# A language-model tower on one core: another order in the mixture-of-experts half, another layer norm in it, and a router matmul of 128 rows

## Chip, core and metric

The kernel runs on one core of a Trainium2 chip. A time is the device time of one execution in microseconds; here three executions of the kernel before took 739.32 to 740.76 us, median 740.33. A separate execution was profiled; all durations below come from it.

## The reference

The input is 128 sequences of 128 token ids. The network has three parts, all in float32 (cut to what is computed):

```python
# 1. position embedding over a graph of equal tokens
A  = where(equal tokens, lower triangle, neither is 0), columns normalised
pe = emb_table[position]; pe = pe / norm(pe, axis=1)
h  = A_in^T-weighted sum of (pe @ W_in.T) + b_oah          # [128, 128, 64]
# 2. attention, 4 heads of 64
h  = h + softmax(q k^T / 8) v @ w_out.T + b_out            # q, k, v from layernorm(h)
# 3. mixture of experts: 8 experts, the best 2 weighted by softmax
x  = layernorm(layernorm(h)) * gamma + beta                # the inner one and the experts' own, folded into one in the kernel
w_full = softmax of the two largest of (x @ Wr + br), 0 for the other six
for e in range(8):
    y += (gelu(x @ W1[e] + b1[e]) @ W2[e] + b2[e]) * w_full[..., e]
h  = h + y
```

## The kernel before

The 128 sequences are worked in 32 groups of four (`GB = 4`). A tile has the 128 tokens of a sequence on the partitions; a group's residual is 128 x 4 x 64, and all of it stays on chip in `resid`. The program is written engine by engine: each engine has its own list of instructions in a fixed order, and semaphores order them against each other. There is no scheduler; what stands first in an engine's list runs first, and a wait blocks everything behind it.

There are two sweeps over the groups. In the first, `step(k)` embeds group k, makes keys and values of group k − 1 and does the attention of groups k − 2 and k − 3. In the second, `expert_step(k)` does the experts. `sweeps` runs steps 0 to 34 of the first and then steps 2 to 34 of the second, the middle ones of each in a loop of two steps.

In the second sweep, for a group g:

- its layer norm: DVE sums the rows (`ln_sum`), POOL subtracts the mean and squares (`squares`), DVE sums the squares and makes the variance, POOL takes the power −1/2 (`inverse_deviation`), DVE multiplies (`ln_normalise`). This is spread over step g. POOL also adds the output bias of attention to the residual of the next group (`add_output_bias`).
- PE turns the normalised rows (`turn_x`), ACT scales and shifts them into `xT` (`scale_x`), DVE splits `xT` into a high part `xhi` and a low part `xlo`. PE multiplies `xT` by the router's weights (`logits`): step g + 1.
- routing on DVE: a dozen small instructions from the logits to the two hot masks, of which the first five run in step g + 1 and the others in step g + 2. ACT takes a tanh of the gap, POOL makes the weights `wfull` in five small operations, PE turns them (line 663), ACT copies them, PE multiplies the second biases by them (line 666).
- first layer, step g + 2: four calls of `first_layer`, each with two experts on the two halves of PE's rows, in three passes (high by high, high by low, low by high) over two PSUM banks. ACT applies Gelu to each bank.
- second layer, step g + 3: four sequences, each with 16 matmuls of 64 columns (line 654). DVE multiplies by the weights (`mix`) and sums over the experts (`mix_sum`). SP stores the group.

PSUM has two banks each for `psS` and `psT`, which hold scores and turned probabilities in the first sweep and first layers in the second, for `psO` (heads, second layers) and `psM` (all the rest: turned rows and weights in one, logits in the other).

In the order of before, PE's step has one first layer, one second layer, in turn, four times, with `turn_x` after the second first layer and the logits after the third second layer. Group 0's norm, turning, scaling, splitting and logits, and group 1's norm, stand in steps 32 and 33 of the attention sweep, between attention's instructions. The lines that write the main tiles are, before: 485 scores, 494 turned probabilities, 507 heads, 519 turned rows, 531 logits, 635 first layer, 705 exponentials, 713 copies of turned probabilities, 722 `xT`, 778 Gelu, 858 maxima, 868 heads divided, 939 `mix`, 949 `mix_sum`, 988 and 992 `xhi` and `xlo`.

Of the kernel before, what the change touches and what calls it, by code (L numbers as in the profile page):

```python
# [30 lines left out]
ALU = mybir.AluOpType  # L31
# [6 lines left out]
GB = 4  # L38
# [27 lines left out]
def build_program(nc, x, x_pad, emb_ext, w_in_t, b_oah, w_qkv, w_out_t, b_out, gamma, beta, w_r, b_r,  # L66
                  w1, b1_t, w2, b2, out):
    with ExitStack() as ctx:
# [9 lines left out]
        def ring(name, shape, dt=F32, n=2):  # L78
# [46 lines left out]
        wr_f = sb("wr_f", [C, E])  # L125
# [15 lines left out]
        hsum = ring("hsum", [T, GB])  # L141
        nmean = ring("nmean", [T, GB])
        xc = ring("xc", [T, GB, C])
        sq = ring("sq", [T, GB, C])
        vsum = ring("vsum", [T, GB])
# [61 lines left out]
        s_b2z, s_w_in_zero = sem("b2z"), sem("w_in_zero")  # L207
# [12 lines left out]
        (b_hsum, b_nmean, b_xc, b_sq, b_vsum, b_var, b_rstd, b_xn, bpe_d, b_xT, b_xhi, b_xs) = (  # L220
            sem(f"b_{n}") for n in ("hsum", "nmean", "xc", "sq", "vsum", "var", "rstd", "xn", "pe_d", "xT", "xhi", "xs"))
# [16 lines left out]
        LOOP_B = (4, 30)  # L238
        HALVES = (0, 64)
        FFN_LOADED = 16 * (10 + GB)  # L240
# [79 lines left out]
        def _(pool):  # L320
# [9 lines left out]
            pool.memset(b2_diag[:], 0.0).then_inc(s_b2z, 1)  # L330

# [32 lines left out]
            def squares(k, par):  # L364

                if at(k, 0):
                    pool.wait_ge(s_xn, NG)
                pool.wait_ge(b_nmean, k + 1)
                ge(pool, b_xn, k - 1)
                pool.tensor_tensor(xc[par][:], resid[:, bass.ds(k * GB, GB), :],  # L370
                                   nmean[par][:].unsqueeze(2).broadcast_to([T, GB, C]), ALU.add).then_inc(b_xc, 1)
                ge(pool, b_vsum, k - 1)
                pool.wait_ge(b_xc, k + 1)
                pool.tensor_tensor(sq[par][:], xc[par][:], xc[par][:], ALU.mult).then_inc(b_sq, 1)

            def add_output_bias(k):
                dst = resid[:, bass.ds(k * GB + GB, GB), :]
                pool.tensor_tensor(dst, dst, b_out_bc[:].unsqueeze(1).broadcast_to([T, GB, C]), ALU.add).then_inc(b_biased, 1)

            def inverse_deviation(k, par):  # L380
                pool.wait_ge(b_var, k + 1)
# [819 lines left out]
```

## Time and profile before

| what | value |
|---|---|
| median of three executions | 740.33 us (739.32 to 740.76) |
| the profiled execution | 740.13 us, of which span 738.4 us |
| PE busy | 689.6 us, 93% |
| PE's weight loads | 514.6 us, 70% |
| DVE busy | 617.3 us, 84% |
| ACT busy | 480.5 us, 65% |
| POOL busy | 302.4 us, 41% |
| 371 to 411 us, between the two sweeps | PE 32.25 of 40.00 us, mean granted clock .78 |

The span is the time from the first to the last instruction; the rest of an execution's time lies around it. The granted clock is the share of 2.4 GHz that PE was given; the lower of its two levels is 1.2 GHz. PE's matmuls are pipelined and their ends are modelled, so what an instruction costs is the distance from its start to the start of the next. A float32 matmul is recorded twice. DMA engines are busy for 5% or less of most of the span.

### The profile page before, as it was taken

How to read it: one execution, taken by the hardware profiler on the slowest of the kernel's cores; microseconds unless marked ns; L12 is line 12 of the kernel's file. 1: busy time of each engine (PE TensorE's matmuls, PEld its weight loads, DVE VectorE, ACT ScalarE, POOL GpSimd, SP SyncE). 2: the span in 40 equal slices, each digit the busy share in tenths (PEclk: the TensorE clock that was granted, in tenths of full speed). 3: DMA queues.
4: the chain of work that ended last, by engine and by line, in shares of the span. 5: the costliest groups of instructions: out<-in, count | busy, mean ns of one | idle time of the engine just before them, and what ended most of it. 6: DMA issues, size and time to landing. Idle time of an engine off the chain costs nothing.

```text
span 738.4 us, 28399 instructions
## 1 busy us (share of the span) xinstructions
PE 689.6 (93%) x9601; PEld 514.6 (70%) x9601; DVE 617.3 (84%) x2015; ACT 480.5 (65%) x1155; POOL 302.4 (41%) x570
## 2 busy tenths in 40 slices
PE   1689999999999999999987999999999999999997
PEld 0466776776776776776765677777777777777775
DVE  2468888888888888888765699999999999999987
ACT  0078788788887887887885455655556555565552
POOL 1245344344344344344366244444444334444320
PEclk9999999999999999999996799999999999999999
DMA  5211111111111111111000000000000000000001
GB/s 116 63 44 45 42 42 44 38 44 45 36 44 45 36 44 44 36 44 30 3 1 1 10 10 14 14 14 14 7 14 14 14 12 10 14 14 14 9 16 24
DMA packets 45330, 20.77 MB, mean 28 GB/s; under 512 B 40530, under 2 KB 41170, under 8 KB 45298
## 3 DMA queue, kind: packets, MB, share of 16 engines
q1 hardware_dynamic: 42914, 19.67, 10.6%
q10 hardware_dynamic: 2336, 0.54, 0.4%
q8 instruction: 19, 0.31, 0.2%
q0 software_dynamic: 48, 0.13, 0.1%
q14 instruction: 13, 0.11, 0.0%
HBM read 16.04 MB, written 4.29 MB: 28 GB/s over the span
## 4 chain that ended last, share of the span: by engine, by line
PE 76%; DVE 7%; issue 6%; ACT 6%; POOL 3%; DMA 1%; SPq 1%; DVEq 0%; ACTq 0%; POOLq 0%
PE psO L654 18%; PE psT L635 8%; PE psT L494 8%; PE psS L635 8%; PE psS L485 7%; ACT prob L705 5%; PE psO L507 5%; PE psM L575 4%; PE psM L531 4%; PE psM L666 3%; DVE nmax L858 3%; PE psM L519 3%; PE psM L555 2%; PE psM L564 2%; DVE xn L1055 2%
## 5 line engine op out<-in xcount | busy, mean ns | idle before, releaser
L654 PEld LDWEIGHTS psO<-w_sb,hT 128*64 128x64 f32 x4096 | 130.5, 138 | 40.4 <-issue 25.8
L705 ACT ACTIVATE prob<-psS,nmax 128x128 f32<-128x128 f32 x512 | 139.5, 383 | 22.5 <-DVE nmax L858 22.5
L654 PE MATMUL psO<-w_sb,hT 128*64 128x64 f32 x4096 | 148.1, 226 | 0.3 <-DVE prod L939 0.3
L778 ACT ACTIVATE hT<-psT,b_sb 128x512 f32<-128x512 f32 x128 | 87.2, 682 | 82.7 <-PE psT L635 82.7
L778 ACT ACTIVATE hT<-psS,b_sb 128x512 f32<-128x512 f32 x128 | 81.1, 684 | 59.4 <-PE psS L635 59.2
L858 DVE TENSOR_REDUCE nmax<-psS 128x4 f32<-128x512 f32 x128 | 86.5, 678 | 14.5 <-PE psS L485 14.5
L507 PE MATMUL psO<-u,probT 128*64 128x65 f32 x2048 | 88.1, 228 | 9.9 <-ACT probT L713 5.5
L949 DVE TENSOR_REDUCE yout<-prod 128x64 f32<-128x576 f32 x128 | 95.7, 748 | 1.4
L507 PEld LDWEIGHTS psO<-u,probT 128*64 128x64 f32 x2048 | 71.6, 138 | 32.7 <-issue 18.2
L939 DVE TENSOR_TENSOR prod<-psO,wfull 128x512 f32<-128x512 f32 x128 | 87.9, 687 | 3.5 <-PE psO L654 3.5
L713 ACT COPY probT<-psT 128x512 f32<-128x512 f32 x128 | 78.2, 613 | 16.1 <-PE psT L494 15.9
L494 PE MATMUL psT<-ident,prob 128*128 128x128 f32 x512 | 77.3, 284 | 7.0 <-ACT prob L705 3.7
L494 PEld LDWEIGHTS psT<-ident,prob 128*128 128x128 f32 x512 | 54.2, 141 | 32.6 <-ACT prob L705 20.0
L370 POOL TENSOR_TENSOR xc<-resid,nmean 128x256 f32<-128x256 f32 x32 | 19.6, 614 | 129.7 <-DVE nmean L963 129.7
L397 POOL TENSOR_TENSOR var<-moments,eps_ln 128x4 f32<-128x4 f32 x32 | 6.5, 204 | 156.7 <-DVE moments L1047 156.7
L485 PE MATMUL psS<-z,xt 64*128 64x256 f32 x512 | 70.3, 391 | 0.0
L1055 DVE TENSOR_SCALAR xn<-resid,moments,rstd 128x64 f32 (+1 forms) x160 | 55.9, 414 | 16.9 <-POOL rstd L400 16.9
L485 PEld LDWEIGHTS psS<-z,xt 64*128 64x128 f32 x512 | 49.3, 189 | 21.6 <-issue 14.8
L348 POOL TENSOR_TENSOR heads<-onorm 128x256 f32<-128x256 f32 x64 | 46.6, 728 | 32.5 <-DVE onorm L868 28.7
L868 DVE TENSOR_TENSOR onorm<-psO,rden 128x512 f32<-128x512 f32 x64 | 44.3, 692 | 4.7
L850 DVE SCALAR_TENSOR_TENSOR rel<-ids,key,causal 128x128 bf16<-128x128 int32 x128 | 38.7, 344 | 8.9 <-DMA ids<-x_ids 8.8
L734 ACT COPY z<-psM 128x512 f32<-128x512 f32 x32 | 18.8, 586 | 33.6 <-PE psM L575 33.6
(140 smaller groups left out, 1283.0 us busy)
## 6 DMA issues: line engine op xcount, KB each, us to landing
ids<-x_ids SPq DMA_DIRECT2D x32, 256.0 KB, 3.3
pe_rows<-table SPq DMA_DIRECT2D x128, 48.0 KB, 1.8
out<-yout SPq DMA_DIRECT2D x32, 128.0 KB, 2.0
qkv<-w_qkv SPq DMA_DIRECT2D x2, 192.0 KB, 3.4
w_f<-w ACTq DMA_DIRECT2D x2, 128.0 KB
w_sb<-w ACTq DMA_DIRECT2D x1, 256.0 KB
table<-emb_tab SPq DMA_DIRECT2D x1, 96.0 KB, 3.9
x_int<-x_ids SPq DMA_DIRECT2D x1, 64.0 KB, 1.8
```

Of the source, the lines that this page charges most:

```text
L485: last = pe.matmul(S[r][:, 2 * q * T:2 * (q + 1) * T], xt[par][half:half + C, tok:tok + T], z[par][half:half + C, own:other + 1:other - ow ...
L494: last = pe.transpose(PT[q][:, h * T:h * T + T], prob[q][:, h, :], ident[:])
L507: last = pe.matmul(O[q][t:t + 64, h * (C + 1):(h + 1) * (C + 1)], probT[q][:, h, t:t + 64], u[par][:, b, h, :], start=True, stop=True)
L635: done = pe.matmul(banks[d][:], w[half:half + C, p, :], x[r][half:half + C, :], start=first, stop=last)
L654: last = pe.matmul(Y[b % 2][t:t + 64].rearrange("p (c e) -> p e c", e=E)[:, e, :], hT[opp][:, e, place(e % 2, b) * T + t:place(e % 2, b) * ...
L705: last = act.activation(prob[q][:, 2 * p + r, :], S[r][:, (2 * q + p) * T:(2 * q + p + 1) * T], ACT.Exp, bias=nmax[r][:, q, p:p + 1])
L713: act.copy(probT[q][:], PT[q][:].rearrange("p (h i) -> p h i", h=HEADS)).then_inc(s_pt, 1)
L778: act.activation(hT[par][:, e, :], L[e % 4][:], ACT.Gelu, bias=b1_sb[:, e:e + 1]).then_inc(b_gelu, 1)
L858: dve.tensor_reduce(nmax[r][:], S[r][:].rearrange("p (q h j) -> p q h j", q=2, h=2), AX.X, ALU.max, negate=True).then_inc(s_nmax, 1)
L939: dve.tensor_tensor(prod[r][:, b, :, 0:E], Y[q][:].rearrange("p (c e) -> p c e", e=E), wfull[r][:, b, :].unsqueeze(1).broadcast_to([T, C, ...
L949: dve.tensor_reduce(yout[r][:, b, :], prod[r][:, b], AX.X, ALU.add).then_inc(b_final, 1)
L1055: last = dve.tensor_scalar(xn[par][:, slot, :], resid[:, bass.ds(k * GB + b, 1), :].rearrange("p o c -> p (o c)"), moments[par][:, b, 0:1] ...
```

## The change

The second sweep's order is written anew on each engine, and four operations change:

- The layer norm takes batch-norm statistics and aggregates on DVE, as attention's norm does; POOL adds epsilon and takes the power; DVE makes the shift −mean x rstd; ACT normalises the rows with five activations of 64 columns (the fifth repeats sequence 0, for the turning in pairs).
- ACT writes `xhi` from PSUM itself with a second activation, so DVE only makes `xlo`.
- The router's weights are a block-diagonal 128 x 16, so that the logits of two sequences come out of one matmul of 128 rows.
- The first three expert steps' instructions no longer stand between attention's; they follow the attention step with which they share a number. `sweeps` now runs expert steps −2 to 2 behind attention steps 30 to 34, and goes on to step 36.

PE in the loop of the second sweep, one half of a step. The names: `psS` and `psT` are the banks of the first layer, `psO` of the second, `psM` of logits, turned weights and biases. Before:

```order
L635 MATMUL psS<-xhi,w_hi 128x512 x2
L635 MATMUL psS<-xhi,w_lo 128x512 x2
L635 MATMUL psS<-xlo,w_hi 128x512 x2
L654 MATMUL psO<-w_sb,hT 64x64 x16
L531 MATMUL psM<-wr_f,xT 128x8 x4
L663 MATMUL psM<-ident,wfull 32x128
L635 MATMUL psT<-xhi,w_hi 128x512 x2
L635 MATMUL psT<-xhi,w_lo 128x512 x2
L635 MATMUL psT<-xlo,w_hi 128x512 x2
L654 MATMUL psO<-w_sb,hT 64x64 x16
L666 MATMUL psM<-b_diag,wT 128x256
```

Now, the same half:

```order
L644 MATMUL psS<-xhi,w_hi 128x512 x2
L644 MATMUL psS<-xhi,w_lo 128x512 x2
L644 MATMUL psS<-xlo,w_hi 128x512 x2
L644 MATMUL psT<-xhi,w_hi 128x512 x2
L644 MATMUL psT<-xhi,w_lo 128x512 x2
L644 MATMUL psT<-xlo,w_hi 128x512 x2
L541 MATMUL psM<-wr_diag,xT 128x16 x2
L663 MATMUL psM<-ident,wfull 32x128
L655 MATMUL psO<-w_sb,hT 64x64 x32
L668 MATMUL psM<-b_diag,wT 128x256
```

Two first layers now stand in a row and two second layers in a row, and the logits are two matmuls instead of four.

ACT at the handover, from the last two pairs' exponentials on. Before:

```order
L705 ACTIVATE prob<-psS,nmax 128x128 x8
L722 ACTIVATE xT<-psM,beta,gamma 128x512
L713 COPY probT<-psT 128x512 x2
L705 ACTIVATE prob<-psS,nmax 128x128 x8
L713 COPY probT<-psT 128x512 x2
L778 ACT_TABLE_LOAD
L778 ACTIVATE hT<-psS,b_sb 128x512 x2
```

Now:

```order
L730 ACTIVATE prob<-psS,nmax 128x128 x8
L738 COPY probT<-psT 128x512 x2
L730 ACTIVATE prob<-psS,nmax 128x128 x8
L746 ACTIVATE xn<-resid,shift,rstd 128x64 x5
L757 ACTIVATE xT<-psM,beta,gamma 128x512
L762 ACTIVATE xhi<-psM,beta,gamma 128x512
L738 COPY probT<-psT 128x512 x2
L746 ACTIVATE xn<-resid,shift,rstd 128x64 x5
L812 ACT_TABLE_LOAD
L812 ACTIVATE hT<-psS,b_sb 128x512 x2
```

Group 0's scaled rows moved behind the last exponentials, with its five normalised rows ahead of them, and the table load for Gelu now follows group 1's normalised rows.

The diff, cut to its core:

```diff
@@ sweeps @@
+        EARLY, LATE = -2, 4
...
-            steps(attention_step, LOOP_A[1], NG + 3)
+            for k in range(LOOP_A[1], NG + 3):
+                attention_step(k, k % 2)
+                if k >= NG + EARLY:
+                    expert_step(k - NG, k % 2)
             handover()
-            steps(expert_step, 2, LOOP_B[0])
+            steps(expert_step, 3, LOOP_B[0])
             looped(eng, expert_step, LOOP_B)
-            steps(expert_step, LOOP_B[1], NG + 3)
+            steps(expert_step, LOOP_B[1], NG + LATE + 1)
@@ tensor @@
-                for i in range(GB):
-                    last = pe.matmul(Lg[:, i * E:(i + 1) * E], xT[r][0:C, i * T:i * T + T], wr_f[:],
+                for i in range(0, GB, 2):
+                    last = pe.matmul(Lg[:, i * E:(i + 2) * E], xT[r][:, i * T:i * T + T], wr_diag[:],
                                      start=True, stop=True)
...
@@ scalar @@
+            act.wait_ge(s_wr_zero, 1)
+            for d in range(2):
+                act.dma_start(wr_diag[d * C:d * C + C, d * E:d * E + E], w_r).then_inc(s_ld_ffn, 16)
...
+            def normalise_rows(g, r):
+                act.wait_ge(b_shift, g + 1)
+                ge(act, bpe_d, g - 1)
+                for slot in range(GB + 1):
+                    b = slot % GB
+                    last = act.activation(xn[r][:, slot, :], resid[:, bass.ds(g * GB + b, 1), :].rearrange("p o c -> p (o c)"),
+                                          ACT.Identity, scale=rstd[r][:, b:b + 1], bias=shift[r][:, b:b + 1])
+                last.then_inc(b_xn, 1)
...
+            def take_x_high(g, r):
+                act.wait_ge(bpe_d, g + 1)
+                ge(act, bpe_l1, 4 * (g - 1))
+                act.activation(xhi[r][:], Dp[:], ACT.Identity, scale=gamma2[:], bias=beta2[:]).then_inc(b_xhi, 1)
@@ vector @@
-            def ln_square_sum(k, par):
-                dve.wait_ge(b_sq, k + 1)
-                ge(dve, b_var, k - 1)
-                dve.tensor_reduce(vsum[par][:], sq[par][:], AX.X, ALU.add).then_inc(b_vsum, 1)
...
+            def ln_halves(g, r):
+                for b in range(GB):
+                    last = dve.bn_stats(halves[r][:, b, :], resid[:, bass.ds(g * GB + b, 1), :].rearrange("p o c -> p (o c)"))
+                last.then_inc(b_halves, 1)
...
+            def ln_shift(g, r):
+                if at(g, 0):
+                    dve.wait_ge(pe_d, NG)
+                ge(dve, b_xn, g - 1)
+                dve.wait_ge(b_rstd, g + 1)
+                dve.scalar_tensor_tensor(shift[r][:], moments[r][:, :, 0], -1.0, rstd[r][:], ALU.mult, ALU.mult) \
+                   .then_inc(b_shift, 1)
```

In PE's new step the order is: two first layers, two second layers of the group before, `turn_x` of the next group, two first layers, logits of the next group, turned weights, two second layers, biases. The wait for the last heads of attention, which stood ahead of the first first layer, now stands ahead of step 3. ACT's step is: the last Gelu of the step before, five normalisations, four Gelus, tanh, `xT`, `xhi`, three Gelus, the copy of the weights. DVE's step is: four statistics of the new group; then, from the logits on, the whole routing of one group down to its second hot mask, with the sums, products and aggregates of other groups and the shift between its small instructions; after the mask one last product. A group's last two products and three of its sums thus moved one step later. POOL's step is: the power, the added epsilon, a group's output bias, the five products of the weights.

## Rows read from the trace of the kernel before

**Rows 1.** Table of stretches: stretch, us; PE, PEld, DVE, ACT, POOL busy; clock; DMA, GB/s.

```profile
429.84:697.90 268.06, 268.06 (x4350) 202.05 (x4352) 253.35 (x781) 155.41 (x287) 116.37 (x234) 1.00 0.05 13
```

**Rows 2.** Order of time, PE, one step: start, us, what.

```profile
510.11 1.05 PE L531 MATMUL psM<-wr_f,xT 64*128 64x8 f32 x8
511.09 0.28 PE L663 MATMUL psM<-ident,wfull 128*32 128x128 f32 x1
511.31 0.50 PE L635 MATMUL psT<-xhi,w_hi 64*128 64x512 f32 x2
511.64 0.39 PE L635 MATMUL psT<-xhi,w_lo 64*128 64x512 f32 x2
511.87 0.40 PE L635 MATMUL psT<-xlo,w_hi 64*128 64x512 f32 x2
512.20 1.15 PE L654 MATMUL psO<-w_sb,hT 128*64 128x64 f32 x32
...
520.41 1.05 PE L531 MATMUL psM<-wr_f,xT 64*128 64x8 f32 x8
```

**Rows 3.** Groups by line, 429.84 to 697.90: busy, mean ns, idle before.

```profile
L531 PE MATMUL psM<-wr_f,xT 64*128 64x8 f32 x208 | 27.4, 255 | 0.0
...
L988 DVE CAST xhi<-xT 128x512 fp32r<-128x512 f32 x26 | 15.5, 597 | 7.6 <-ACT xT L722 6.6
...
L958 DVE TENSOR_REDUCE hsum<-resid 128x4 f32 (+1 forms) x26 | 10.9, 418 | 2.8 <-issue 2.8
...
L980 DVE TENSOR_TENSOR xn<-xc,rstd 128x256 f32<-128x256 f32 x26 | 10.8, 415 | 0.0
```

**Rows 4.** Order of time, PE, first layers at the handover.

```profile
398.47 0.66 PE L635 MATMUL psS<-xlo,w_hi 64*128 64x512 f32 x2
398.90 0.66 PE L635 MATMUL psT<-xhi,w_hi 64*128 64x512 f32 x2
399.33 0.66 PE L635 MATMUL psT<-xhi,w_lo 64*128 64x512 f32 x2
```

**Rows 5.** Order of time, PE, attention's value products.

```profile
341.12 0.69 PE L507 MATMUL psO<-u,probT 128*64 128x65 f32 x16
...
388.92 1.15 PE L507 MATMUL psO<-u,probT 128*64 128x65 f32 x32 [0.88 <-DVE onorm L868]
```

**Rows 6.** Order of time, DVE, attention's statistics and aggregates.

```profile
101.51 0.60 DVE L1037 BATCH_NORM_STATS2 halves<-resid 128x6 f32 x4
...
103.05 0.37 DVE L1047 BATCH_NORM_AGGREGATE moments<-halves 128x2 f32<-128x6 f32 x4
```

**Rows 7.** Order of time, DVE, the second hot mask and the product behind.

```profile
509.50 0.18 DVE L932 TENSOR_TENSOR hot<-rank,best 128x32 f32<-128x32 f32 x1
509.60 0.68 DVE L939 TENSOR_TENSOR prod<-psO,wfull 128x512 f32<-128x512 f32 x1
```

**Rows 8.** Order of time, POOL, a power and the last weight product.

```profile
404.61 1.02 POOL L382 TENSOR_TENSOR rstd<-var,minus_half 128x4 f32<-128x4 f32 x1
...
510.50 0.25 POOL L431 TENSOR_TENSOR wfull<-hmul,hot 128x32 f32<-128x32 f32 x1 [0.17 <-POOL hmul L426]
```

**Rows 9.** Order of time, ACT, table load, scaled rows and tanh.

```profile
394.28 1.28 ACT L778 ACT_TABLE_LOAD   x1
...
507.16 0.78 ACT L722 ACTIVATE xT<-psM,beta,gamma 128x512 f32<-128x512 f32 x1
...
508.41 0.20 ACT L785 ACTIVATE th<-gap 128x4 f32<-128x4 f32 x1
```

**Rows 10.** Order of time, DVE, group 0's high part and last heads.

```profile
386.18 0.43 DVE L988 CAST xhi<-xT 128x512 fp32r<-128x512 f32 x1 [2.67 <-ACT xT L722]
...
396.54 0.69 DVE L868 TENSOR_TENSOR onorm<-psO,rden 128x512 f32<-128x512 f32 x1
```

**Rows 11.** Order of time, PE, first pass of step 3.

```profile
408.75 0.79 PE L635 MATMUL psS<-xhi,w_hi 64*128 64x512 f32 x2
```

**Rows 12.** Order of time, DVE, the last sum.

```profile
735.03 0.75 DVE L949 TENSOR_REDUCE yout<-prod 128x64 f32<-128x576 f32 x1
```

More of the change, by code:

```diff
@@ L628, in first_layer @@
                 n = GB * g + p
+                if at(g, 0) and p == 0:
+                    pe.wait_ge(s_exp, B)
+                    pe.wait_ge(s_pt, B)
                 if p == 0:
@@ L636, in first_layer, with second_layer @@
                 done.then_inc(bpe_l1, 1)
+            def second_layer(g, b, r):
+                if b == 0:
+                    pe.wait_ge(b_gelu, 8 * (g + 1))
+                ge(pe, b_prod, 4 * g + b - 1)
+                for e in range(E):
+                    tok = place(e % 2, b) * T
+                    for t in HALVES:
+                        last = pe.matmul(Y[b % 2][t:t + 64].rearrange("p (c e) -> p e c", e=E)[:, e, :],
+                                         hT[r][:, e, tok + t:tok + t + 64], w2_sb[:, e, :], start=True, stop=True)
+                last.then_inc(bpe_y, 1)
@@ new lines, in expert_step @@
+                if live(k - 2):
+                    first_layer(k - 2, 0, par)
+                    first_layer(k - 2, 1, par)
+                if live(k - 3):
+                    second_layer(k - 3, 0, opp)
+                    second_layer(k - 3, 1, opp)
+                if live(k - 1):
+                    turn_x(k - 1, opp)
+                if live(k - 2):
+                    first_layer(k - 2, 2, par)
+                    first_layer(k - 2, 3, par)
+                if live(k - 1):
+                    logits(k - 1, opp)
@@ L768, in step, with activate, squash_gap @@
                     exps(2 * a + 1, 1)
+            def activate(g, e, r):
+                act.wait_ge(bpe_l1, 4 * g + e // 2 + 1)
+                if e % 2 == 0:
+                    ge(act, bpe_y, 4 * (g - 1))
+                act.activation(hT[r][:, e, :], L[e % 4][:], ACT.Gelu, bias=b1_sb[:, e:e + 1]).then_inc(b_gelu, 1)
+            def squash_gap(g, r):
+                act.wait_ge(b_gap, g + 1)
+                ge(act, b_whalf, g - 1)
+                act.activation(th[r][:], gap[r][:], ACT.Tanh, scale=0.5).then_inc(b_th, 1)
@@ L770, in expert_step, with take_weights @@
+            def take_weights(g, r):
+                act.wait_ge(bpe_wT, g + 1)
+                ge(act, bpe_yb, g - 1)
+                act.copy(wT[r][:], Wb[0:GB * E, 256:256 + T]).then_inc(b_wT, 1)
             def expert_step(k, par):
                 opp = 1 - par
[L772 to L789 removed]
@@ new lines, in ln_moments @@
+            def ln_moments(g, r):
+                for b in range(GB):
+                    last = dve.bn_aggr(moments[r][:, b, :], halves[r][:, b, :])
+                last.then_inc(b_moments, 1)
+            def ln_shift(g, r):
+                if at(g, 0):
+                    dve.wait_ge(pe_d, NG)
+                ge(dve, b_xn, g - 1)
+                dve.wait_ge(b_rstd, g + 1)
+                dve.scalar_tensor_tensor(shift[r][:], moments[r][:, :, 0], -1.0, rstd[r][:], ALU.mult, ALU.mult) \
+                   .then_inc(b_shift, 1)
```

329 lines of the change are left out of this document (136 added, 193 removed).

## The prediction

> **What bounds the kernel now.** I read the table of stretches first, for the half of the program that the change rewrites. Between 429.84 and 697.90 us, 26 steps of the expert sweep, PE is busy in 268.06 of 268.06 us at a granted clock of 1.00, that is 2.4 GHz; DVE has 253.35, ACT 155.41, POOL 116.37 [rows 1]. So a step costs what PE's instructions cost, and DVE is 5% behind it. Then PE's order of time in one step: the logits of step k start at 510.11 and those of the next step at 520.41, 10.30 us, with no stop in between [rows 2]. The 26 steps give 268.06 / 26 = 10.31. Within a step the reader is to see the seams. A first layer is three passes of 512 columns over two banks; they start .33, .23 and .33 apart (511.31, 511.64, 511.87, then the second layer at 512.20). The middle distance is what a pass costs, and the outer two hold about .10 each for the change of kind before and after.
>
> **PE's part of the change.** Three things shorten a step.
>
> Logits: four matmuls of 8 columns become two of 16 with 128 rows. Each is recorded twice, so 8 records become 4. They last .255 each and the eight span 1.05 [rows 2, 3]: a record costs (1.05 − .255) / 7 = .114, and four of them .455. Bounds: .98 / 2 = .49 if the 8 cost only their number (510.11 to 511.09), and nothing if a load of 128 rows cost twice one of 64.
>
> First-layer seams: the new order has two first layers in a row, twice in a step. Where before has such a pair, in a slower stretch at the handover where each pass takes .43, the seam (398.47 to 398.90) is no longer than the distance inside the second layer (398.90 to 399.33) [rows 4]. So a seam saves the .10 at the end of one and the .10 at the start of the next: .20, twice a step, .40. Bounds 0 and .40.
>
> Second-layer seams: two in a row twice, as attention's value products show: 16 records alone span .69, 32 in a row 1.15 [rows 5]. Since a next kind starts .07 ahead of the modelled end (the logits end at 511.16, the next starts at 511.09 [rows 2]), two apart take .62 + .69 = 1.31; a seam saves .16, two of them .32. Bounds 0 and .32.
>
> PE's step is then 10.31 − .455 − .40 − .32 = 9.13.
>
> **Who is late next.** DVE has 253.35 / 26 = 9.74 a step. It loses the copy to the high part (.60), the normalised rows (.42), two sums over rows (.42 each, the second taken like the first) and three small ones counted at nothing: 1.86 [rows 3]. It gains four statistics (.60) and four aggregates (.37) as attention has them [rows 6], and the shift (as a small one of .18 [rows 7]): 1.15. That makes 9.03. But a chain runs through it: logits, routing on DVE to the second hot mask, four small products on POOL, the turned weights on PE directly behind the next step's logits, so this chain has exactly one step of time. In DVE's new row everything stands in it but the statistics (.60), the last product (.68) and the mask's own .18, which leaves 9.03 − 1.46 = 7.57. From the mask's start to the end of the weights POOL now takes 509.50 to 510.75, 1.25 [rows 7, 8]. With two semaphore hops of .1 before and .1 after, the chain needs 9.0 to 9.2. It is level with PE's 9.13; I take 9.2 for a step, 1.11 less than now.
>
> ACT has 155.41 / 26 = 5.98, and gets a second 512-wide activation (.78 [rows 9]) and five of 64 columns from SBUF, which no row shows: between the .20 that the tanh of 4 columns takes and the .78 of 512 columns [rows 9]. A straight line between the two gives .27; I take .3 each, 1.5. Then ACT has 8.3 and hides under 9.2. The Trainium skill (ScalarE: Activation LUTs, What ACT_TABLE_LOAD costs) gives an activation with pointer operands a large fixed part beside its columns, and VectorE: DVE Perf Modes, in its section on the TRN2 errata, asks for tiles of 512 or more elements because of it: a rule against five small activations in place of one wide DVE product. By its figures one costs an estimated .33 ahead of the next, five 1.7; a step would stay under PE's, and the sum the same.
>
> POOL loses two 256-wide operations and gains one small addition, and stays far below. The zeroed 128 x 16 router weights, a memset on POOL and one more DMA on ACT's queue at the start, I cost at nothing: behind that DMA wait ACT's last loads, and their first reader, DVE's split of the expert weights, comes in attention's step 1, behind PE's first step; uncovered, it is the issue of one DMA, once. The bias additions of groups 0 and 1, moved into attention's steps 30 and 31, lie beside PE, which sets attention's step; uncovered they are two 256-wide additions on POOL.
>
> **The handover.** Before, group 0's norm stood in the middle of attention's last steps, and DVE stopped 2.67 us for group 0's scaled rows ahead of the last maxima [rows 10]. This stop goes: −2.7. What is late next: group 0's norm now stands behind ACT's last exponentials and ahead of its last two copies of turned probabilities. These copies get behind five normalisations (1.5), PE's four transposes between them (1.0, an estimate after the 1.05 of eight small records [rows 2]) and two 512-wide activations (.78 each): +4.1. So the last head product, which ended at 396.54 + .69 = 397.23 [rows 10], comes about 1.4 later. Behind it the first Gelu waits for group 1: POOL does group 1's power, 1.02 [rows 8], only after the additions of the last heads; then come ACT's five, 1.5, and the table load of 1.28 [rows 9], which ran ahead of need and now stands behind them: 3.8 us and the additions. Before, the whole stretch from 397.23 to step 3 at 408.75 took 11.5 [rows 11], with stops of its own that cover part of this; I add 1.5 to it. The handover costs −2.7 + 4.1 + 1.5 = +2.9; bounds −2.7, if all else hides, and −2.7 + 4.1 + 3.8 = +5.2. The Trainium skill (ScalarE: Activation LUTs, What ACT_TABLE_LOAD costs) adds a drain of about 1.4 us to every table load. The row of before shows 1.28 alone; by the page the sum would be an estimated 1.4 higher.
>
> **The end.** Behind the last product stood one sum (.75 [rows 12]); now three do, as the last two products moved a step later: +1.4. Bounds .7 and 1.5.
>
> **The sum.** Steps 3 to 32 are 30 times −1.11 = −33.3; step 33 has no logits, only the seams: −.7. Handover +2.9, end +1.4: −29.7. The profiled execution took 740.13 (span 738.4), so 710.4; the median of the three runs, 740.33, lies .2 above it: 710.6.
>
> **Rivals.**
> (a) The chain or DVE is slower than laid out: short DVE instructions stretch beside POOL, and PE stops at the turned weights. For: DVE is only 5% behind now, and the copy to the high part, .60 in the mean, takes .43 at 386.18 [rows 3, 10]. Against: the instructions that stretch most are among those removed. With .3 to .6 more a step, 9.5 to 9.8: 719 to 728.
> (b) The change does not do what it says on PE: register instructions and waits between the paired layers keep the seams. Then only the logits save, 30 times .455 = 13.7, and handover and end take 4.3: 730.9. For: in the program's loops a wait stands between two layers. Against: the pair of [rows 4] waits too and shows no seam.
> (c) Slower: ACT becomes the bound. Its queue holds the five normalisations ahead of the four Gelus, the tanh and the scaled rows, each of which PE or POOL waits for. If a 64-wide activation from SBUF costs as much as the 512-wide one, .78, ACT's step is 5.98 + .78 + 3.9 = 10.66, above the 10.31 of now: +10.5 and 4.3, so 755. It decides from (10.31 − 6.76) / 5 = .71 each, or .68 with the 4.3 us of handover and end spread over the steps. Against: nothing in the trace has a cost without regard to its columns at that height.
> (d) The savings of PE are eaten by a chain at 10.2 us a step: no change.
>
> **How the numbers follow.** Forecast .72, with 703 (the chain below 9.0, a handover that gains) to 717 (a step of 9.4) as its own range; (a) .15; (b) .06; (c) .05; (d) .02. The range of 703 to 725 takes in the forecast and most of (a) and leaves (b), (c) and (d) out. A difference under .2%, 1.5 us, can't be told from none by these measurements. Faster: .72 + .15 + .06 = .93; same .02; slower .05.
>
> **What would show it.** Right: steps of 9.1 to 9.3 in PE's order of time, four records of logits at distance .11, first layers whose six passes start .33 and then .23 apart, PE busy throughout at granted clock 1.00, ACT near 8.3 busy a step. The chain at work would show as PE idle ahead of the turned weights, released by POOL. The handover would show the last maxima without a stop, ACT's table load behind the normalised rows, and step 3 near 411. It is wrong if a step stays above 9.6, or if ACT's normalisations cost over .55 each.

## The result, and the profile after

| | before | after |
|---|---|---|
| median of the runs | 740.50 us (739.32 to 740.76, four runs) | 707.35 us (706.81 to 708.42, four runs) |
| ratio | | .9558, 95% interval .9543 to .9572 |
| the profiled execution | 740.13 us, span 738.4 | 706.81 us, span 705.0 |

The kernel is faster by 33 us. The forecast was 710.6, 3.2 us more; the measured time lies inside the forecast's own range. Cut at the first pass of steps 3, 4 and 33 on PE, the two spans come apart like this, in us:

| stretch | before | after | difference | forecast |
|---|---|---|---|---|
| up to step 3 | 408.75 | 411.77 | +3.02 | +2.9 |
| step 3 | 12.42 | 10.43 | -1.99 | -1.11 |
| steps 4 to 32, 29 of them | 298.80 (10.303 each) | 264.04 (9.105 each) | -34.76 | -32.2 |
| step 33 to the end | 18.43 | 18.76 | +.33 | -.7 + 1.4 |
| span | 738.4 | 705.0 | -33.4 | -29.7 |

Of the 3.7 us by which the span's forecast missed, 2.6 lie in one term, what a step costs in steps 4 to 32, and .9 in step 3.

The table of stretches of the changed kernel over these 29 steps (stretch; PE, weight loads, DVE, ACT, POOL busy; clock; DMA share; GB/s):

```profile
422.20:686.24 264.04, 264.04 (x4728) 210.17 (x4727) 243.05 (x916) 234.16 (x492) 84.68 (x227) 1.00 0.07 15
```

PE is still busy throughout at full clock, as in [rows 1]: its row of instructions sets the step before and after. DVE has 8.38 us a step, where it had 9.74, and ACT 8.07, where it had 5.98.

PE's order of time in one step of the changed kernel (start, duration, line, count), beside [rows 2]:

```profile
500.87 0.62 PE L541 MATMUL psM<-wr_diag,xT 128*128 128x16 f32 x4
501.34 0.27 PE L663 MATMUL psM<-ident,wfull 128*32 128x128 f32 x1
501.54 2.09 PE L655 MATMUL psO<-w_sb,hT 128*64 128x64 f32 x64
503.55 0.69 PE L668 MATMUL psM<-b_diag,wT 32*128 32x256 f32 x2
504.18 0.50 PE L644 MATMUL psS<-xhi,w_hi 64*128 64x512 f32 x2
...
504.75 0.40 PE L644 MATMUL psS<-xlo,w_hi 64*128 64x512 f32 x2
504.97 0.40 PE L644 MATMUL psT<-xhi,w_hi 64*128 64x512 f32 x2
...
505.78 2.08 PE L655 MATMUL psO<-w_sb,hT 128*64 128x64 f32 x64
...
509.98 0.62 PE L541 MATMUL psM<-wr_diag,xT 128*128 128x16 f32 x4
```

From 500.87 to 509.98 is 9.11. The logits take .47 up to the next start (before .98), two first layers 1.60 (504.18 to 505.78; apart they were 2 x .89), two second layers 2.01 (before 2 x 1.08). The inner seam of the first layers is gone: 504.75 to 504.97 is an ordinary distance, and .33 stands only at the two ends.

### The profile page after: what moved, and what is told of

It reads as the page before. It is cut to its first block, busy times and chain, and to the rows that moved or that the text cites. A ratio compares the mean times of both kernels' runs of the same rounds, so it can differ in the third digit from the quotient of the medians.

```text
span 705.0 us, 28514 instructions
## 1 busy us (share of the span) xinstructions
PE 651.7 (92%) x9473; PEld 497.7 (71%) x9473; DVE 575.0 (82%) x2079; ACT 548.1 (78%) x1347; POOL 257.0 (36%) x539
## 3 DMA queue, kind: packets, MB, share of 16 engines
HBM read 16.05 MB, written 4.29 MB: 29 GB/s over the span
## 4 chain that ended last, share of the span: by engine, by line
PE 68%; issue 10%; DVE 9%; ACT 5%; POOL 4%; DMA 1%; SPq 1%; DVEq 1%; POOLq 0%; ACTq 0%
PE psO L655 16%; PE psT L504 7%; PE psS L644 7%; PE psS L495 7%; PE psT L644 6%; PE psO L517 5%; PE psM L585 5%; ACT prob L730 4%; DVE xn L1108 3%; PE psM L668 3%; PE psM L565 2%; PE psM L529 2%; PE psM L574 2%; DVE nmax L912 2%; PE psM L541 2%
## 5 line engine op out<-in xcount | busy, mean ns | idle before, releaser
L655 PEld LDWEIGHTS psO<-w_sb,hT 128*64 128x64 f32 x4096 | 124.8, 138 | 17.0 <-issue 11.5
L655 PE MATMUL psO<-w_sb,hT 128*64 128x64 f32 x4096 | 133.8, 224 | 0.6 <-DVE prod L993 0.5
L517 PEld LDWEIGHTS psO<-u,probT 128*64 128x64 f32 x2048 | 71.5, 138 | 31.6 <-issue 17.5
L812 ACT ACTIVATE hT<-psT,b_sb 128x512 f32<-128x512 f32 x128 | 84.2, 686 | 0.0
L746 ACT ACTIVATE xn<-resid,shift,rstd 128x64 f32 (+1 forms) x160 | 56.5, 430 | 13.9 <-DVE shift L1032 11.9
L420 POOL TENSOR_TENSOR var<-moments,eps_ln 128x4 f32<-128x4 f32 x32 | 6.5, 202 | 157.2 <-DVE moments L1100 157.2
L378 POOL TENSOR_TENSOR var<-moments,eps_ln 128x4 f32<-128x4 f32 x32 | 6.5, 202 | 111.9 <-DVE moments L1023 111.9
```

Source lines behind the costliest of these rows:

```text
L517: last = pe.matmul(O[q][t:t + 64, h * (C + 1):(h + 1) * (C + 1)], probT[q][:, h, t:t + 64], u[par][:, b, h, :], start=True, stop=True)
L655: last = pe.matmul(Y[b % 2][t:t + 64].rearrange("p (c e) -> p e c", e=E)[:, e, :], hT[r][:, e, tok + t:tok + t + 64], w2_sb[:, e, :], star ...
L812: act.activation(hT[r][:, e, :], L[e % 4][:], ACT.Gelu, bias=b1_sb[:, e:e + 1]).then_inc(b_gelu, 1)
```

## The experiments

Times are compared with 707.35 us; the kernel before ran beside each group of experiments at 739.67 to 740.65. Line numbers in an experiment are its own and can be shifted by a few.

### Parts of the step on PE

**The router of before in the changed kernel.**

```diff
-                for i in range(0, GB, 2):
-                    last = pe.matmul(Lg[:, i * E:(i + 2) * E], xT[r][:, i * T:i * T + T], wr_diag[:],
+                for i in range(GB):
+                    last = pe.matmul(Lg[:, i * E:(i + 1) * E], xT[r][0:C, i * T:i * T + T], wr_diag[0:C, 0:E],
```

> The changed kernel with the router of before: four matmuls of 64 rows and 8 columns a step instead of two of 128 rows and 16 columns; all else as changed. Theory (a step costs PE's row): the eight records take .98 us up to the next instruction where the four take .47, so each of about 30 steps gets .51 longer: +15.3, 722.6 us, a step of 9.61. By the prediction's term of .455: +13.7, 721.0. Rival (the router's matmuls lie beside something that is late anyway, the chain through DVE): the time stays at 707.4 within 2 us.

Measured: 717.77 us (715.48 to 719.98), ratio .9683 (.9654 to .9713). PE's order of time:

```profile
506.70 0.40 PE L644 MATMUL psT<-xlo,w_hi 64*128 64x512 f32 x2
506.92 0.95 PE L541 MATMUL psM<-wr_diag,xT 64*128 64x8 f32 x8
507.81 0.28 PE L663 MATMUL psM<-ident,wfull 128*32 128x128 f32 x1
...
516.36 0.95 PE L541 MATMUL psM<-wr_diag,xT 64*128 64x8 f32 x8
```

A step is 9.44: the router as such is worth .33, not .51. The rest belongs to its place. The eight records take .89 behind a first layer, where they took .98 behind a second layer [rows 2], and they start .22 after the first layer's last pass, where the 128-row logits start .33 after it. So the seam is not one between two operations: first layer and 64-row logits are two kinds of matmul and have none. It stands where a matmul on 64 rows is followed by one on 128, or the other way. Rows are not all of it: in the kernel before, where `turn_x` (128 x 128) is followed by a second layer (128 x 64), the last of its four records starts .20 ahead of the second layer, and its records otherwise start .11 apart. So a change of columns alone costs .09 there. The Trainium skill has a rule for it in TensorEngine Tiling (Array Packing), Key Properties: a change of the array's tiling mode drains TensorE, a change of tile does not. By that rule the seams count the changes of tiling; the rows of this run agree, .22 without a change of rows against .33 with one. This kernel's runs spread over 4.5 us, and the profiled one is the longest; 9.7 of its 13.2 us over the changed kernel's span are the 29 steps' .33, the others lie mostly at the handover, where PE's clock was lower (.59 from 408.75 to 421.17 us, against .76 in the changed kernel).

**First and second layers in turn, as before.** On PE the order becomes first layer 0, second layer 0, first layer 1, second layer 1, `turn_x`, first layer 2, second layer 2, first layer 3, logits, turned weights, second layer 3, biases:

```diff
                 if live(k - 2):
                     first_layer(k - 2, 0, par)
+                if live(k - 3):
+                    second_layer(k - 3, 0, opp)
+                if live(k - 2):
                     first_layer(k - 2, 1, par)
                 if live(k - 3):
-                    second_layer(k - 3, 0, opp)
                     second_layer(k - 3, 1, opp)
...
```

> The changed kernel with first and second layers in turn on PE, as before, logits and turned weights still behind the last first layer; all else as changed. Theory (the seams cost PE time): .38 us a step for the first layers and .29 for the second by the rows of the two kernels, .67 together, 30 times: +20, 727.5 us; by the prediction's .40 and .32: +21.6, 729. The first layer's passes stand .33, .23 and .33 apart again. Rival (the order saved by waits, and not by seams; or the seams are hidden): 707.4 within 2 us.

Measured: 730.18 us (729.93 to 730.87), ratio .9863 (.9846 to .9879), 22.8 more. PE's order of time, with the ends of two steps:

```profile
500.16 0.62 PE L541 MATMUL psM<-wr_diag,xT 128*128 128x16 f32 x4
...
502.74 0.50 PE L644 MATMUL psS<-xhi,w_hi 64*128 64x512 f32 x2
...
503.64 1.15 PE L655 MATMUL psO<-w_sb,hT 128*64 128x64 f32 x32
...
510.14 0.62 PE L541 MATMUL psM<-wr_diag,xT 128*128 128x16 f32 x4
...
519.91 0.62 PE L541 MATMUL psM<-wr_diag,xT 128*128 128x16 f32 x4
```

A first layer alone takes .90 again (502.74 to 503.64). The steps are 9.98 and 9.77 in turn. The 9.77 is PE's row alone: .66 over 9.11, the seams, close to the forecast's .40 + .32 = .72. The other .21 is a stop ahead of 502.74, once in two steps: with one second layer fewer between the logits and the next first layer, the low part, which stands behind the logits in DVE's queue, comes late (it ends at 502.59).

**The router alone in the kernel before.** The same two matmuls of 128 rows, with the zeroed weights and the second DMA, in the kernel before.

> The kernel before with one edit: the block-diagonal router of 128 x 16. Theory (PE's row is the bound of before, alone): .455 to .51 us a step, 30 steps: -13.7 to -15.3, 725.2 to 726.8 us. Rival (DVE, with 9.74 us of work in a step that would become 9.8, or its chain from the logits to the weights, takes over at once): less than half of that, 733 us or more, and PE idle ahead of the turned weights or of the first layers.

Measured: 732.07 us (731.67 to 732.19), ratio .9886 (.9869 to .9902): 8.6 less, between the two theories. PE's order of time, logits and turned weights:

```profile
507.53 0.62 PE L532 MATMUL psM<-wr_diag,xT 128*128 128x16 f32 x4
508.49 0.28 PE L664 MATMUL psM<-ident,wfull 128*32 128x128 f32 x1 [0.34 <-POOL wfull L432]
...
517.83 0.62 PE L532 MATMUL psM<-wr_diag,xT 128*128 128x16 f32 x4
...
527.71 0.62 PE L532 MATMUL psM<-wr_diag,xT 128*128 128x16 f32 x4
```

PE's row became .51 shorter, 9.79, but steps take 10.30 and 9.88 in turn, and PE stops ahead of the turned weights. So in the kernel before PE was busy in 268.06 of 268.06 us, and yet with the shorter router DVE and POOL hold one step of two within .03 us of its old length. Of the router's .51 a step only half came through. By how long POOL's weights lie ready before PE turns them in the kernel before (.33 and .52 us in turn), more room was to be seen than there was. The logits end .43 earlier, but DVE's first routing instruction comes 1.00 and 1.41 after their start, where it came 1.09 and 1.15: work of other groups stands ahead of it in DVE's queue. In the changed kernel the router's saving comes through. DVE has 8.38 us a step there instead of 9.74; that this is why was not tested by itself, apart from the copy below.

### The chain and ACT

**How much room the chain has.** In the changed kernel, the end of POOL's weights and the start of their turning on PE, in two steps that follow each other:

```profile
500.85 0.25 POOL L411 TENSOR_TENSOR wfull<-hmul,hot 128x32 f32<-128x32 f32 x1 [0.26 <-POOL hmul L404]
...
509.65 0.26 POOL L411 TENSOR_TENSOR wfull<-hmul,hot 128x32 f32<-128x32 f32 x1 [0.17 <-POOL hmul L404]
```

The turning starts at 501.34 and 510.44, .24 and .53 after the weights' ends. Where PE does wait for them, it starts .05 to .06 after their end (in the next experiment they end at 504.48 and the turning starts at 504.54). So the room is about .18 in one step of two and .48 in the other. Every second step of the loop is so; the steps written out behind the loop all have the larger room.

**The high part on DVE again.**

```diff
-                    take_x_high(k - 1, opp)
...
+                    x_high(k - 2, par)
                     x_low(k - 2, par)
...
```

The new `x_high` copies `xT`, and PE's two waits for `xhi` become waits for `xT`.

> The changed kernel with the high part made by DVE from xT again, ahead of the low part, instead of by ACT's second activation. DVE gets one copy of .43 to .60 us a step, inside the chain from the logits to the turned weights; ACT loses .66. Theory (the chain has slack: the weights end .53 us ahead of the turned weights, and DVE stands still .66 us a step ahead of the logits): nothing to +.07 us a step, 707 to 709.5. Rival, as the prediction laid the chain out (9.0 to 9.2 us, level with PE's row): +.4 to +.6 a step, 719 to 725 us, with PE idle ahead of the turned weights, released by POOL.

Measured: 712.99 us (712.80 to 713.43), ratio .9628 (.9612 to .9644). The expectation of no loss fell: I had read the room of .53 in one step and taken it for all. PE's order of time:

```profile
503.72 0.62 PE L541 MATMUL psM<-wr_diag,xT 128*128 128x16 f32 x4
504.54 0.28 PE L663 MATMUL psM<-ident,wfull 128*32 128x128 f32 x1 [0.20 <-POOL wfull L411]
...
513.19 0.62 PE L541 MATMUL psM<-wr_diag,xT 128*128 128x16 f32 x4
...
522.30 0.62 PE L541 MATMUL psM<-wr_diag,xT 128*128 128x16 f32 x4
```

Steps of 9.47 and 9.11: the step with .18 of room loses .36, the one with .48 takes the copy, .51 from start to start, for nothing. The second activation on ACT is worth 5.6 us, nearly all of it through the chain: PE stops ahead of the turned weights, released by POOL.

**More normalisations on ACT: eight, and eleven, in place of five.** The added ones write to a buffer that nothing reads.

```diff
+                for slot in range(3):        # 6 in the second kernel
+                    act.activation(spare[r][:, slot, :], resid[...], ACT.Identity, scale=rstd[r][:, b:b + 1], bias=shift[r][:, b:b + 1])
                 for slot in range(GB + 1):
```

> The changed kernel with eight normalising activations a step in place of five (the first three write to a buffer that nobody reads). ACT gets 3 x .332 = 1.0 us a step, as if each of the five cost .53; it is busy 8.07 of 9.10 us now, so 9.07. Theory (ACT hides to the edge, and then its tanh, which stands behind the Gelus, makes POOL's weights late by some .4 where the chain has .17 us of slack in one step of two and .48 in the other): +.25 in one step of two, +3, 709 to 712 us. The prediction's rival of ACT, which decides from .68 to .71 each: below its point, so far under the 740 of before. Rival (nothing depends on ACT below its full step): 707.4 within 1.5.

> The same with eleven normalising activations in place of five: 6 x .332 = 2.0 us more a step on ACT, as if each of the five cost .73, just past the point of .68 to .71 from which the prediction's rival of ACT decides. Theory: ACT's step is 8.07 + 2.0 = 10.07 us of work and sets the pace: +.97 x 30 = +29, 736 us, or with ACT's waits for the turned rows, .72 a step, not hidden, up to 758; PE idle in every step, released by ACT. Rival (ACT's queue has more room than its busy time says, by overlap): under 725.

Measured: 711.26 us (708.83 to 712.88), ratio .9600 (.9580 to .9621) with eight; 731.80 (730.37 to 732.76), ratio .9890 (.9870 to .9911) with eleven. With eight, steps are 9.10 and 9.25: again only the one with little room loses, by .14, less than expected, and the handover gives the rest of the 3.9 us. With eleven, the table of stretches says who sets the pace (columns as above):

```profile
430.00:690.00 260.00, 252.74 (x4322) 192.04 (x4322) 225.73 (x847) 260.00 (x609) 78.75 (x213) 1.00 0.06 14
```

ACT is busy in 260 of 260 us, and a step is 9.80. The expectation of 10.07 was too high because it added busy times, in which one activation's end overlaps the next one's start. By distances between starts, ACT's step is 9.80 with eleven, and with five 6 x .332 less, 7.8. So ACT had 1.3 us to spare in the changed kernel, not 1.0, and even eleven normalisations are faster than the kernel before.

**The biases in halves.**

```diff
-                pe.matmul(Wb[:, 0:GB * C], wT[r][:], b2_diag[:], start=True, stop=True).then_inc(bpe_yb, 1)
+                for t in HALVES:
+                    last = pe.matmul(Wb[t:t + 64, 0:GB * C], wT[r][:, t:t + 64], b2_diag[:], start=True, stop=True)
```

> The changed kernel with the matmul of the second biases split into two of 64 rows of output, as the second layers are. If the two halves run side by side, as the second layer's do, its .62 us up to the next instruction become .3 to .4. Theory (PE's row is the bound, and the chain to the weights has .17 us of slack in one step of two and .48 in the other): -.17 and -.25 in turn, 30 steps: -5 to -7, 700.5 to 702.5 us, with PE idle ahead of the turned weights in one step of two. Rival 1 (the chain has no part in it): -.25 to -.3 in every step, 698.5 to 700. Rival 2 (the halves of 32 rows don't run side by side, two more records cost): 707 to 714.

Measured: 706.64 us (706.14 to 707.46), ratio .9550 (.9536 to .9564), not to be told from the changed kernel. PE's order of time:

```profile
504.41 0.65 PE L669 MATMUL psM<-b_diag,wT 32*64 32x256 f32 x4
504.99 0.50 PE L644 MATMUL psS<-xhi,w_hi 64*128 64x512 f32 x2
```

Four records of half the width take .58 where two whole ones took .63. The trace has them in pairs: the two halves start .01 apart (504.41 and 504.42, then 504.67 and 504.68). So the halves do run side by side, but a pair takes nearly as long as the whole matmul: each half still moves all 256 columns of `b2_diag`. Cutting a whole matmul in two wins next to nothing here (.05 a step). None of the three expectations was right.

### The handover

The changed kernel at the handover: ACT from the last exponentials to the first Gelu (in brackets the stop ahead, and who ended it).

```profile
387.33 2.17 ACT L730 ACTIVATE prob<-psS,nmax 128x128 f32<-128x128 f32 x8 [1.22 <-DVE nmax L912]
389.34 1.79 ACT L746 ACTIVATE xn<-resid,shift,rstd 128x64 f32<-128x64 f32 x5
392.46 0.78 ACT L757 ACTIVATE xT<-psM,beta,gamma 128x512 f32<-128x512 f32 x1 [1.33 <-PE psM L529]
...
393.80 0.58 ACT L738 COPY probT<-psT 128x512 f32<-128x512 f32 x1
395.36 0.59 ACT L738 COPY probT<-psT 128x512 f32<-128x512 f32 x1 [0.98 <-PE psT L504]
401.79 1.76 ACT L746 ACTIVATE xn<-resid,shift,rstd 128x64 f32<-128x64 f32 x5 [5.84 <-DVE shift L1032]
403.56 1.28 ACT L812 ACT_TABLE_LOAD   x1
404.86 0.69 ACT L812 ACTIVATE hT<-psS,b_sb 128x512 f32<-128x512 f32 x1
```

And DVE's last heads there:

```profile
397.30 0.21 DVE L919 RECIPROCAL rden<-psO 128x8 f32<-128x8 f32 x1 [7.59 <-PE psO L517]
397.61 0.69 DVE L922 TENSOR_TENSOR onorm<-psO,rden 128x512 f32<-128x512 f32 x1
```

ACT's last exponentials in the kernel before:

```profile
390.55 2.18 ACT L705 ACTIVATE prob<-psS,nmax 128x128 f32<-128x128 f32 x8 [3.43 <-DVE nmax L858]
```

They started at 390.55. Now it is 387.33, 3.22 earlier: the stop of [rows 10] is gone. The copies stand behind group 0's rows, and the last head product ends at 398.30. Then everything waits for group 1's shift, which DVE makes behind POOL's power, for the rows that ACT makes with it from 401.79 on, for the load and for the Gelu. Five edits take this apart; distances are from the start of the last exponentials to the first pass of step 3: 24.44 in the changed kernel, 18.20 before.

**The table load ahead**, by one Gelu of one column:

```diff
+                if at(k, 2):
+                    act.activation(warm[:], minus_half[:, 0:1], ACT.Gelu)
                 if live(k - 1):
                     normalise_rows(k - 1, opp)
```

> The changed kernel with one Gelu of a single column on ACT at the handover, behind the last copy of turned probabilities and ahead of group 1's normalised rows, where ACT stands still for 5.84 us, so that the table load lies there. Theory (the load stands between group 1's rows and the first Gelu, and PE's next first layer waits for that Gelu): 1.28 us earlier, 706.1 us, the first Gelu near 403.6. By the Trainium skill's rule of a drain beside each load (ScalarE: Activation LUTs, What ACT_TABLE_LOAD costs) it would be about 2.7 earlier; the trace shows the first Gelu 1.30 behind the load's start, without one. Rival (PE waits there for something else, the turned rows or the clock): 707.4 within .5.

Measured: 705.15 us (704.53 to 705.81), ratio .9527 (.9514 to .9540). ACT:

```profile
396.81 1.28 ACT L829 ACT_TABLE_LOAD   x1
...
402.64 1.76 ACT L746 ACTIVATE xn<-resid,shift,rstd 128x64 f32<-128x64 f32 x5 [4.34 <-DVE shift L1034]
404.31 1.24 ACT L812 ACTIVATE hT<-psS,b_sb 128x512 f32<-128x512 f32 x2
```

The Gelu follows the rows at once, and the time falls by about 2.2 where 1.28 was expected; the distance falls to 22.45, by 2.0. The load costs no more than itself: in the changed kernel it starts .02 after the last row's end, and the first Gelu 1.30 after the load's start (403.56 to 404.86); here too the one-column Gelu starts 1.29 after it. The Trainium skill's drain beside a load (ScalarE: Activation LUTs, What ACT_TABLE_LOAD costs) is thus not what the 2.0 hold; the traces contradict it here. Of the 2.0, 1.4 lie ahead of the first Gelu (16.1 from the last exponentials, where it was 17.5): the load, and .1 because the Gelu now overlaps the last row. The other .6 lie behind it, up to step 3, where PE's clock is .68 against .50 in the changed kernel; that the clock is the reason was not tested.

**POOL's power for group 1 ahead of the last heads' additions:**

```diff
-                if live(k - 1):
+                if live(k - 1) and not at(k, 2):
                     inverse_deviation(k - 1, opp)
...
+                if at(k, 1):
+                    inverse_deviation(1, 1)
```

> The changed kernel with POOL's power for group 1 ahead of the additions of the last heads instead of behind them. Theory (at the handover group 1's shift waits for POOL's additions of the last heads and the power, 1.50 us of stop on DVE, and ACT, PE and the first Gelu wait for the shift in turn): the shift at 399.8 instead of 401.59, the whole line behind it 1.8 us earlier, 705.5 us. The prediction put these 3.8 us of power, rows and load on the path, in part covered. Rival (PE's next first layer waits for something else): 707.4 within .5.

Measured: 704.20 us (703.54 to 707.52), ratio .9527 (.9507 to .9547). The distance is 21.84, 2.6 less: the theory holds, and the power stood on the path. Group 1's rows start at 399.58 on ACT instead of 401.79.

**Attention's last step ahead of group 0's rows on ACT and PE:**

```diff
                 attention_step(k, k % 2)
-                if k >= NG + EARLY:
+                if k >= NG + EARLY and not (late and k == NG + 1):
+                    if late and k == NG + 2:
+                        expert_step(1, 1)
                     expert_step(k - NG, k % 2)
```

> The changed kernel with attention's last step ahead of group 0's rows, turning and logits on ACT and PE (DVE and POOL as changed), so that the last two copies of turned probabilities no longer stand behind five normalisations, the turning and two wide activations. Theory (that queue, +4.1 us by the prediction, is what delays the last heads): the last head product ends at 395.5 instead of 398.3, the first of the first layers stands 2.4 us earlier, 705 us. Rival (group 0's rows and group 1's then come later by as much, and the handover only changes its order): 707.4 within .5 or later.

Measured: 699.95 us (699.31 to 702.82), ratio .9465 (.9447 to .9483): 7.4 less, three times the expectation. ACT's copies and DVE's last heads, in this kernel:

```profile
387.84 2.18 ACT L732 ACTIVATE prob<-psS,nmax 128x128 f32<-128x128 f32 x8 [1.21 <-DVE nmax L914]
390.24 1.10 ACT L740 COPY probT<-psT 128x512 f32<-128x512 f32 x2 [0.23 <-PE psT L506]
391.24 1.76 ACT L748 ACTIVATE xn<-resid,shift,rstd 128x64 f32<-128x64 f32 x5
```

```profile
392.44 0.69 DVE L924 TENSOR_TENSOR onorm<-psO,rden 128x512 f32<-128x512 f32 x1
```

The last head product ends 5.3 us after the last exponentials' start; in the changed kernel it is 11.0, in the kernel before 6.7. So the queue ahead of these two copies costs 5.7 us against no queue at all, where I had reckoned with 2.8 (398.3 to 395.5). Group 0's rows, behind the copies now, come only 1.4 later (391.24 and 389.34, each from its own exponentials). I had not reckoned with PE's clock: with fewer stops it is .84 from 390 to 400 us and .84 from 400 to 410, against .66 and .56. Of the 7.4 the trace shows less: its execution took 701.24, 5.6 under the changed kernel's 706.81, and the distance to step 3 falls by 6.2, to 18.23.

**All three, and all three with an edit at the end** (turned weights of step 33 behind its last two second layers, and the last Gelu ahead of the weights' copy):

> The changed kernel with three edits at the handover together: the table load ahead, the power ahead, attention's last step ahead on ACT and PE. Theory (each shortens the same line from the last exponentials to step 3, and in part the same stretch): 3.5 to 5.5 us less, 702 to 704, and PE nearer full clock there. Rival (one of them already gives all there is): 705 us, as with the table load alone.

> The same three and an edit at the end: in step 33 the turned weights stand behind the last two second layers, which need nothing of them, and the last Gelu ahead of the weights' copy. Theory (DVE stands still 1.28 us for these second layers, and PE .41 ahead of the turned weights): the last products .7 us earlier, 701 to 703.5. Rival (the end waits for the weights all the same): as without the edit.

Measured: 701.05 us (700.44 to 701.63), ratio .9474 (.9461 to .9487), and 700.11 us (698.50 to 701.30), ratio .9460 (.9445 to .9475). Neither can be told from the last kernel's 699.95. With all three the distance is 17.26, against 18.23 with attention's step ahead alone, 1.0 less, but that does not show in the medians; the three savings are not added up, since each shortens the same line. The edit at the end fails too: DVE's order of time there,

```profile
686.06 0.69 DVE L1003 TENSOR_TENSOR prod<-psO,wfull 128x512 f32<-128x512 f32 x1 [0.58 <-PE psO L659]
...
688.23 0.63 DVE L1054 TENSOR_TENSOR prod<-psM,resid 128x256 f32<-128x256 f32 x1 [0.55 <-PE psM L672]
```

shows a stop of .58 where 1.28 stood, and a new one of .55 two instructions later, for the biases, which need the turned weights. The three kernels near 700 us are 1% faster than the changed one; the simplest is the one with attention's last step ahead.

## Why the prediction was right, and where it was not

**The bound.** PE's row set the step before, as read in the prediction. After, the forecast had the row (9.13) and the chain (9.0 to 9.2) level, and gave the step to the chain; PE's row alone sets it. The time came out .5% under the forecast.

**PE's terms.** Logits -.455, first layers -.40, second layers -.32: PE's step 9.13. By the rows it is 9.105, with -.51, -.37 and -.30. The sum holds, but what the terms were said to be does not quite. Of the logits' .51 the router itself is .33, and .18 come from putting logits behind a first layer; the 64-row router would have had that .18 too.

**The step taken, 9.2.** This is the step of the prediction that failed, and most of the miss: 30 times .1 is 3 us. The chain was forecast at 9.0 to 9.2 and let set the pace. It needs 8.9 in one step of two and 8.6 in the other, as the room of .18 and .48 under 9.1 says. The size was off in the sum for DVE: 9.03 was forecast, 8.38 is there. Three small instructions that go, the negative mean, the variance and the fifth normalised row, were counted at nothing. The trace of before has them:

```profile
L982 DVE TENSOR_SCALAR xn<-xc,rstd 128x64 f32<-128x64 f32 x26 | 6.4, 248 | 0.0
...
L963 DVE TENSOR_SCALAR nmean<-hsum 128x4 f32<-128x4 f32 x26 | 4.4, 171 | 0.2
L974 DVE TENSOR_SCALAR var<-vsum 128x4 f32<-128x4 f32 x26 | 4.1, 157 | 0.0
```

.25, .17 and .16 make .58, and 9.03 less .58 is 8.45. With 8.38 in place of 9.03 the forecast's sum for the chain would have been 8.4, too little by .2 to .5. So its 9.0 came near the 8.9 of the tighter step partly by luck: one term was too large, the others too small. (Its two hops of .1 came out at .04 and .12 behind the logits, and .05 ahead of the turned weights.) Rival (a), the chain as the bound, was thus nearer than the 29 unbroken steps look: the copy of .42 that the change took off DVE is enough to bring it on in half the steps.

**ACT.** 8.3 us of busy time was forecast, 8.07 is there. A normalisation was taken at .3 and starts .33 after the one ahead (1.67 from 505.97 to 507.64 for five, in the kernel with eleven). The Trainium skill's figures gave an estimated .33 (ScalarE: Activation LUTs, What ACT_TABLE_LOAD costs), and the trace agrees with it. Rival (c) put its point at .68 to .71 each. With eleven, as if each cost .73, the kernel is still 1% faster than before; the point lies higher, since busy times overlap.

**Seams kept, rival (b).** The new order does remove them: with first and second layers in turn again the kernel takes 22.8 us more, of which .66 a step are seams.

**The handover.** +2.9 was forecast and +3.02 measured, term by term: the exponentials -3.22 for -2.7, the copies' queue +4.29 (11.0 less 6.7) for +4.1, the stretch behind the last heads +1.95 (13.47 for 11.52) for +1.5. The terms erred in both directions and the sum agrees partly by that. The 1.4 us of drain, which stood in a sentence of its own, did not show.

**The end.** Step 33 and the end were forecast at -.7 + 1.4, and +.33 came. Three sums follow the last product, as forecast, in PE's shadow no longer:

```profile
699.18 1.37 DVE L993 TENSOR_TENSOR prod<-psO,wfull 128x512 f32<-128x512 f32 x2
700.46 2.06 DVE L1003 TENSOR_REDUCE yout<-prod 128x64 f32<-128x576 f32 x3
```

They end 1.97 after the last product's end at 700.55; before, one sum of .75 stood there [rows 12]: +1.2. That the end is shorter than forecast by .4 was not traced further.

**Step 3.** It gained 1.99, .9 more than forecast. Its part of the handover's low clock was not in the sum: it takes 1.3 more than a later step at a mean clock of .85, and took 2.1 more before, at .81.

## What to carry to other kernels

An engine that is busy all the time can still be level with a chain that shows no stop: look, in two steps in a row, at how long a result lies ready before it is used. A saving brought no more than that here and can bring less: results lay ready for .28 and .47 longer than needed in the kernel before, and the router's .51 brought .02 and .43. Put matmuls on the same rows and columns of the array next to each other, and add an engine's work by the distances between starts, small instructions included. Where one stage hands over to the next, an in-order queue makes the old stage's last results wait behind the new stage's first: take those results first.

## What was not expected of the hardware

- The seam on PE goes with the shape of the matmul's part of the array and not with the operation: 64-row logits start .22 after a 64-row first layer's pass, 128-row logits .33 after it. A change of columns alone shows a seam of .09 from `turn_x` on 128 x 128 to a second layer on 128 x 64 in the kernel before, and none at another place: the logits on 128 x 128 are followed by the turned weights on 128 x 32 at .47 for four records, .12 each, and eight records of one kind take .11 each.
- One step of two of the loop has .3 us less room in its chain than the other, though both hold the same work; the steps written out behind the loop have the larger room. The trace of the changed kernel shows where it goes. In the tighter step DVE's first routing instruction and the sum behind it start .75 and .99 after the logits' start (492.51 and 492.76), in the other .66 and .76 (501.53 and 501.63). That .23 stays on DVE up to the mask, and the last weight product on POOL starts .50 after the one ahead of it, against .41. In the tighter step the trace has register instructions on DVE between these two (492.56 to 492.71), in the other none; that they are the cause was not tested.
- PE's clock at the handover goes with the stops: .66 and .56 of full speed from 390 to 410 us in the changed kernel, .84 and .84 with attention's last step ahead. With the table load ahead, 1.4 us of stop gone gave 2.0 us up to step 3.
